# Weight preparation in the prologue of a fused cross-attention and FP4 feed-forward kernel, rearranged over the engines

## The diff under test

A block of weight rows is now one unit at full width (1408, or gate and up side by side, 1024) instead of two halves. VectorE does the whole rounding (two fused steps on the square of the values, then the scale); GpSimd has no part in it. A slot of VectorE's program ends the previous unit, divides the present one and begins the next, whose raw rows come through two buffers. For gate and up TensorE transposes the rounded f32 rows into two PSUM banks, transposes a bf16 copy made by ScalarE into a third bank, and subtracts that copy from the first two with a matmul by minus the identity; ScalarE copies both results into the weights' high and low halves. The transposes in a slot are those of the unit before. The single-turn loop for the last block is unrolled.

```diff
         plan = []
         for i in range(KC):
-            plan += [("quant", i), *attention_fills[2 * i], ("round", i), *down_fills(i - 1),
+            plan += [("unit", i), *attention_fills[2 * i], ("square", i), *down_fills(i - 1),
                      *attention_fills[2 * i + 1]]
-        plan += [("bias", None), *down_fills(KC - 1)]
-        fills = [entry for entry in plan if entry[0] not in ("quant", "round")]
+        plan += [("unit", KC), ("bias", None), ("square", KC), *down_fills(KC - 1)]
+        fills = [entry for entry in plan if entry[0] not in ("unit", "square")]
+        w_loaded = w0_loaded, w1_loaded
+        def unit_loaded(u):
+            return w_loaded[u % 2], sum(16 if v < KC else 32 for v in range(u % 2, u + 1, 2))
         def filled(group):
...
-            with eng.Fori(WOVEN + 1, IC) as i:
+            for i in range(WOVEN + 1, IC):
                 gate_up(i)
             weights_end()
...
         @block.sync
         def _(sp):
+            def unit_free(u):
+                at_least(sp, w_val, u - 1)
             def down_rows(i):
-                at_least(sp, w_val, 2 * i)
-                sp.dma_start(raw[:], w_down[i * P:(i + 1) * P, :]).then_inc(w_loaded, 16)
+                unit_free(i)
+                sp.dma_start(raw[:, i % 2], w_down[i * P:(i + 1) * P, :]).then_inc(w_loaded[i % 2], 16)
+            def gate_up_rows(i):
+                unit_free(i + KC)
+                rows = slice(i * P, (i + 1) * P)
+                sp.dma_start(raw[:, (i + KC) % 2, 0:D], w_gate[rows, :]).then_inc(w_loaded[(i + KC) % 2], 16)
+                sp.dma_start(raw[:, (i + KC) % 2, D:2 * D], w_up[rows, :]).then_inc(w_loaded[(i + KC) % 2], 16)
             def load_keys(b):
...
-            def weight_end(half, width, at, *hq_free):
-                cols = slice(half * width, (half + 1) * width)
-                pool.wait_ge(w_sum, at)
-                own.did(pool.tensor_tensor(hs[:, cols], hm[:, cols], hs[:, cols], ALU.subtract), w_sub, at)
-                own.after()
-                if hq_free:
-                    pool.wait_ge(*hq_free)
-                own.did(pool.tensor_tensor(blocks(hq[:, cols]), blocks(hs[:, cols]),
-                                           spread(w_sc[:, half], 3, width // FP4_BLOCK), ALU.mult), w_quant, at)
-            for i in range(KC):
-                for half in range(2):
-                    weight_end(half, HALF, 2 * i + half + 1,
-                               *((prep_ps, fills.index(("down", (i - 1, half + 1))) + 1) if i else ()))
-                if i == 0:
-                    pool.wait_ge(bias_loaded, 16 * 3)
-                    split_bv()
+            pool.wait_ge(bias_loaded, 16 * 3)
+            split_bv()
             own.restart()
-            for half in range(2):
-                weight_end(half, D, 2 * KC + half + 1)
             def gate_up(i):
-                for half in range(2):
-                    weight_end(half, D, 2 * i + 2 * KC + half + 1, w_ps, 2 * i - 1 + half)
+                pass
...
-                    pe.wait_ge(w_quant, 2 * i + (1 if m == 0 else 2))
+                    pe.wait_ge(w_quant, i + 1)
...
             pe.wait_ge(prep_lo, len(fills))
+            def rows_turned(i):
+                pe.wait_ge(w_quant, i + KC + 1)
+                at_least(pe, w_lo, i)
+                for half in range(2):
+                    for kc in range(KC):
+                        pe.matmul(rows_ps[half][:, kc * P:(kc + 1) * P],
+                                  hq[:, half * D + kc * P:half * D + (kc + 1) * P], ident[:], start=kc == 0, stop=False)
+                pe.wait_ge(w_high, i + 1)
+                at_least(pe, w_hi, i)
+                for k in range(2 * KC):
+                    ins = pe.transpose(rows_high_ps[:, k * P:(k + 1) * P], h_h[:, i % 2, k * P:(k + 1) * P], ident_b[:])
+                ins.then_inc(w_hi_ps, 1)
+                for half in range(2):
+                    for kc in range(KC):
+                        k = half * KC + kc
+                        ins = pe.matmul(rows_ps[half][:, kc * P:(kc + 1) * P], h_h[:, i % 2, k * P:(k + 1) * P],
+                                        minus_ident[:], start=False, stop=kc == KC - 1)
+                ins.then_inc(w_lo_ps, 1)
             def gate_up(i):
-                for half in range(2):
-                    pe.wait_ge(w_quant, 2 * i + 2 * KC + half + 1)
-                    at_least(pe, w_lo, 2 * i + half - 1)
-                    for kc in range(KC):
-                        ins = pe.transpose(rows_ps[half][:, kc * P:(kc + 1) * P],
-                                           hq[:, half * D + kc * P:half * D + (kc + 1) * P], ident[:])
-                    ins.then_inc(w_ps, 1)
+                rows_turned(i - 1)
             def weights_end():
-                pe.wait_ge(w_lo, 2 * IC)
-            gate_up(0)
+                rows_turned(IC - 1)
+                pe.wait_ge(w_lo, IC)
...
-            def weight_grid(half, width, at):
-                cols = slice(half * width, (half + 1) * width)
-                square(h_sq[:, cols], hv[:, cols], w_val, at, w_square)
-                act.wait_ge(w_square, at)
-                at_least(act, w_sub, at - 2)
-                act.activation(hm[:, cols], h_sq[:, cols], ACT.Identity, bias=GRID_BASE).then_inc(w_grid, 1)
+            def unit_square(u):
+                width = INNER if u < KC else 2 * D
+                square(h_sq[:, 0:width], hv[:, 0:width], w_val, u + 1, w_square)
-                if kind == "quant":
+                if kind == "unit":
-                if kind == "round":
-                    for half in range(2):
-                        weight_grid(half, HALF, 2 * what + half + 1)
+                if kind == "square":
+                    unit_square(what)
...
                 ins.then_inc(prep_hi, 1)
                 n += 1
-            def gate_up_high(i, half):
-                act.wait_ge(w_ps, 2 * i + half + 1)
-                act.copy(wguT[:, half, HI, :, bass.ds(i * P, P)],
-                         rows_ps[half][:].rearrange("p (k n) -> p k n", k=KC)).then_inc(w_hi, 1)
-            def gate_up(i, first=False):
-                if not first:
-                    gate_up_high(i - 1, 0)
-                for half in range(2):
-                    weight_grid(half, D, 2 * i + 2 * KC + half + 1)
-                if not first:
-                    gate_up_high(i - 1, 1)
+            def rows_cast(i):
+                act.wait_ge(w_quant, i + KC + 1)
+                at_least(act, w_lo_ps, i - 1)
+                act.copy(h_h[:, i % 2, 0:2 * D], hq[:, 0:2 * D]).then_inc(w_high, 1)
+            def rows_split(i):
+                cols = slice(i * P, (i + 1) * P)
+                act.wait_ge(w_hi_ps, i + 1)
+                act.copy(wguT[:, :, HI, :, cols], rows_high_ps.rearrange("p (h k n) -> p h k n", h=2, k=KC)).then_inc(w_hi, 1)
+                act.wait_ge(w_lo_ps, i + 1)
+                act.copy(wguT[:, :, LO, :, cols], psum[:, 0:2, :].rearrange("p h (k n) -> p h k n", k=KC)).then_inc(w_lo, 1)
+            def gate_up(i):
+                rows_cast(i - 1)
+                unit_square(i + KC)
+                rows_split(i - 1)
             act.wait_ge(kv_stored, 32)
             def weights_end():
-                gate_up_high(IC - 1, 0)
-                gate_up_high(IC - 1, 1)
-            gate_up(0, first=True)
+                rows_cast(IC - 1)
+                rows_split(IC - 1)
...
-            def weight_job(name, cols, divided, squared, done):
-                part = [t[:, cols] for t in (raw, hv, h_sq, hm, hs, hq)]
-                return Job(name, *part, w_sc[:, name], (cols.stop - cols.start) // FP4_BLOCK,
-                           divided, squared, done)
-            def weight_jobs(width, before):
-                return [weight_job(s, slice(s * width, (s + 1) * width),
-                                   *((sem, before + (s + 1)) for sem in (w_val, w_grid, w_sum)))
-                        for s in range(2)]
-            def weight_start(jobs, before):
-                at_least(dve, w_sum, before)
-                for step in (top, scale, inverse):
-                    for job in jobs:
-                        step(job)
-                for job in jobs:
-                    divide(job)
-            def weight_sum(job, before):
-                at_least(dve, w_quant, before - 1 + job.name)
-                result_scale(job)
-                dve.wait_ge(*job.squared)
-                own.did(dve.tensor_tensor(job.tot, job.mag, job.val, ALU.subtract), *job.done)
+            def unit_job(u):
+                width = INNER if u < KC else 2 * D
+                part = [t[:, 0:width] for t in (raw[:, u % 2], hv, h_sq, hs, hq)]
+                return Job("w", *part, w_sc[:, u % 2], width // FP4_BLOCK, (w_inverse, u + 1), (w_val, u + 1),
+                           (w_square, u + 1), (w_quant, u + 1))
+            def unit_begin(u):
+                if u < UNITS:
```

(84 more changed lines are left out.)

## What the kernel has to compute

```python
def fp4_quant_dequant(x):                 # blocks of 16 along the last dimension
    xb = x.reshape(..., n // 16, 16)
    scale = maximum(max(abs(xb)) / 6.0, 1e-12)
    xn = xb / scale
    return GRID[searchsorted(MID, abs(xn))] * sign(xn) * scale   # 0 .5 1 1.5 2 3 4 6

x = x + attention(layernorm(x), ctx, mask)          # x [4, 2048, 512], ctx [4, 77, 512], 16 heads
y = layernorm(x)
fp4_linear = lambda a, w: fp4_quant_dequant(a) @ fp4_quant_dequant(w).T
h = silu(fp4_linear(y, w_gate)) * fp4_linear(y, w_up)   # w_gate, w_up [1408, 512]
out = x + fp4_linear(h, w_down)                         # w_down [512, 1408]
```

## Where the time went without the edit

| | us |
|---|---|
| median of 3 runs | 2169.0 |
| profiled execution | 2174.64 |
| its span | 2172.8 |
| PE busy | 1977.6 (91%) |
| DVE busy | 1763.1 (81%) |
| ACT busy | 1150.7 (53%) |
| POOL busy | 523.7 (24%) |

### One profiled run, no edit

One profiled execution on the slowest core, in us unless ns is written; L12 is line 12 of the kernel. 1 busy time (PEld: TensorE's weight loads), 2 busy tenths in 40 slices (PEclk: granted clock), 3 DMA queues, 4 the chain that ended last, 5 costly groups with the idle time before them and its releaser, 6 DMA issues.

```text
span 2172.8 us, 62951 instructions
## 1 busy us (share of the span) xinstructions
PE 1977.6 (91%) x24960; PEld 1233.6 (57%) x24960; DVE 1763.1 (81%) x2676; ACT 1150.7 (53%) x2489; POOL 523.7 (24%) x524
## 2 busy tenths in 40 slices
PE   6333899999999999999999999999999999999987
PEld 4222555566566665666655666566665666656643
DVE  7767788888888888888888888888888888888873
ACT  4444555555555555555555555555556555555521
POOL 4543122212222222212222122221222212222110
PEclk9656999999999999999999999999999999999988
DMA  5222554565456654565555655456554565445642
GB/s 166 79 69 64 107 108 104 122 133 122 102 116 133 133 115 104 114 133 132 112 110 117 133 129 113 105 119 133 128 119 105 120 133 129 113 104 121 129 89 53
DMA packets 660741, 248.18 MB, mean 114 GB/s; under 512 B 612598, under 2 KB 613622, under 8 KB 660702
## 3 DMA queue, kind: packets, MB, share of 16 engines
q1 hardware_dynamic: 659118, 247.66, 51.8%
q10 hardware_dynamic: 1584, 0.01, 0.1%
HBM read 65.97 MB, written 34.82 MB: 46 GB/s over the span
## 4 chain that ended last, share of the span: by engine, by line
PE 19%; DVE 18%; SPq 17%; POOL 17%; issue 12%; DMA 11%; ACT 5%; POOLq 0%; DVEq 0%; ACTq 0%; another core or an unknown queue 0%
PE psum L607 12%; SPq L353 11%; DMA t_room<-halves 11%; POOL ln_rstd L502 5%; POOL ln_var_eps L500 4%; DVE h_room L884 4%; POOL ln_shift L504 4%; DVE neg_max L1046 3%; PE psum L536 3%; POOL h_room L475 2%; DVE h_room L1040 2%; DVE x_new L1061 2%; ACT q_room L819 2%; PE psum L652 2%; DVE p_h L852 2%
## 5 line engine op out<-in xcount | busy, mean ns | idle before, releaser
L607 PE MATMUL psum<-wguT,t_room 128*128 128x352 bf16 x6144 | 945.1, 314 | 48.1 <-DMA t_room<-halves 41.1
L607 PEld LDWEIGHTS psum<-wguT,t_room 128*128 128x128 bf16 x6144 | 598.2, 98 | 381.4 <-issue 41.5
L536 PE MATMUL psum<-wdT,ph_room 128*128 128x512 bf16 x2112 | 469.0, 381 | 12.9 <-DMA ph_room<-h_room 12.9
L500 POOL TENSOR_TENSOR ln_var_eps<-ln_mean_var,eps 128x1 f32<-128x1 f32 x128 | 103.6, 809 | 1433.6 <-DVE ln_mean_var L1010 999.5
L536 PEld LDWEIGHTS psum<-wdT,ph_room 128*128 128x128 bf16 x2112 | 207.2, 98 | 264.3 <-DMA ph_room<-h_room 13.7
L761 ACT ACTIVATE silu_g<-psum 128x352 f32<-128x352 f32 x256 | 118.8, 464 | 368.5 <-PE psum L607 362.5
L767 ACT ACTIVATE probs<-psum,neg_max 128x77 f32<-128x77 f32 x1024 | 244.2, 347 | 22.8 <-DVE neg_max L1046 22.8
L1046 DVE TENSOR_REDUCE neg_max<-psum 128x8 f32<-128x616 f32 x128 | 101.9, 798 | 145.6 <-PE psum L652 145.6
L536 PE MATMUL psum<-woT,t_room 128*128 128x512 bf16 x768 | 179.2, 384 | 11.8 <-DMA t_room<-halves 9.9
L536 PE MATMUL psum<-t_room,wqT 128*128 128x128 bf16 x3072 | 186.1, 221 | 0.9 <-issue 0.4
L536 PEld LDWEIGHTS psum<-t_room,wqT 128*128 128x128 bf16 x3072 | 176.4, 99 | 5.6 <-issue 0.6
(11 more groups left out here) (102 smaller groups left out, 2549.7 us busy)
## 6 DMA issues: line engine op xcount, KB each, us to landing
io_room<-in_x_dram SPq DMA_DIRECT2D x128, 256.0 KB, 3.0
x_scratch<-x_new SPq DMA_DIRECT2D x64, 256.0 KB
x_cur<-x_scratch SPq DMA_DIRECT2D x64, 256.0 KB, 2.7
out_dram<-io_room SPq DMA_DIRECT2D x64, 256.0 KB
t_room<-halves SPq DMA_TRANSPOSE x192, 3.4
raw<-in_L_ffn_w_down_dram SPq DMA_DIRECT2D x4, 704.0 KB, 4.2
raw<-in_L_ffn_w_gate_dram SPq DMA_DIRECT2D x11, 256.0 KB, 2.7
raw<-in_L_ffn_w_up_dram SPq DMA_DIRECT2D x11, 256.0 KB, 2.9
```

What stands on the lines that cost most here:

```text
L500: own.did(pool.tensor_tensor(var_eps, mean_var[:, 1:2], eps[:], ALU.add))
L536: ins = pe.matmul(dst, left(i), right(j), start=first and n == 0, stop=last and n == len(PRODUCTS) - 1)
L607: ins = pe.matmul(ps[:, 0:CW], xqT[:, i, kc, :], wguT[:, which, j, kc, cols], start=(kc == 0 and i == j), stop=(kc == KC - 1 and i == LO))
```

## Expected

The prediction took the prologue's chain through GpSimd, and TensorE's and ScalarE's places in the weight slots, to set the change. Its terms, 12 + 2 - 4 - 3, gave 7 us gained: 2162 us, range 2147 to 2176.

## Measured

| | before | after |
|---|---|---|
| median, us | 2169.45 (4 runs, 2167.74 to 2172.46) | 2188.6 (4 runs, 2187.01 to 2190.19) |
| profiled execution, us | 2174.64 | 2187.01 |
| its span, us | 2172.8 | 2185.2 |
| PE / DVE / ACT / POOL busy, us | 1977.6 / 1763.1 / 1150.7 / 523.7 | 1985.0 / 1766.0 / 1150.2 / 451.8 |

The account below looks back on a forecast made before the run.

Parts of the forecast that it names:

- The chain runs through GpSimd, and taking it out shortens the slots: Prologue: GpSimd's two rounding lines hold 35% of the chain from 0 to 215 us; it and VectorE seem to hold each other up.
- TensorE's wait shrinks from 10.9 to 7.5 us, 10 to 13 us in all: Weight slots: TensorE's transposes end 3.3 us sooner after VectorE's first step, leading at three or four of ten slots.
- VectorE's own slot shrinks from 7.1 to about 6.7 us, another 2: Weight slots in the prologue: VectorE's own work per slot gets shorter, gaining another 2 us.
- ScalarE's late copies cost some 4 us in all, net: "norm" and "first" points: normalisation starts 8.9 us after VectorE, not 5.4; about 3 us each where it leads.
- The w_down stretch is level: w_down blocks: VectorE takes on about 1.8 us a block and waits for the second load, but loses GpSimd's interference; level.
- GpSimd's interference: w_down stretch: VectorE is freed of being held up by GpSimd, offsetting its added work and wait; no separate size given.
- Loads: w_down stretch: VectorE waits for the second load ahead of its first fills; no separate size given.
- The last unit drains 2 to 4 us longer: End of the weight slots: the last unit passes through VectorE, ScalarE, TensorE and ScalarE again, 2 to 4 us more.
- The loop keeps its time: Loop after the prologue: the change touches only the prologue; the loop keeps its instructions and 30 us a tile.
- The strongest way to the other side: Slots: ScalarE's copies lead at seven of ten, TensorE's wait at two; 14 us lost, near 2183; slower by over 0.2% 0.23.

## Looking back

### Why the prediction was wrong

The measured time is 2188.6 us against 2169.45, 19 us slower, where about 7 us faster was forecast. The main cause is ScalarE's place in the ten weight slots: its two copies of gate and up's halves (1.01 and 1.02 us) stand at the end of the slot, behind TensorE's products for the same unit, and the normalisations and Q halves of the attention stand behind them in program order. Between VectorE's first statistics of x and the row maxima of the third tile's scores, the stretch that holds the slots, VectorE waited 29.7 us for ScalarE, before the change 11.8. With the copies alone moved to the start of the next slot it waited 6.8 us, and the kernel took 2169.83 us, ratio 0.9997 [0.9985, 1.0008]. A second loss, 10.4 us of VectorE's work and waits on w_down and the attention weights ahead of the first statistics, is left when the copies are moved; the gains of the slots then pay for it, which is why that kernel only draws level.

- "The chain runs through GpSimd, and taking it out shortens the slots": half right. GpSimd's two lines left the chain, where they held 35% of 0 to 215 us, and VectorE's steps took 1.22 us for 1024 columns each, where the subtraction beside GpSimd had averaged 1.05 us for 512. The stretch of the slots got longer all the same, from 136.99 to 147.24 us.
- "TensorE's wait shrinks from 10.9 to 7.5 us, 10 to 13 us in all": mis-sized; its terms add up to 3.4 us a slot (3.3 was written), and in the slot it shrank to 9.7, and VectorE's waits for TensorE in the stretch of the slots fell by 8.8 us (24.7 to 15.9). An f32 matmul by the identity was priced as an f32 transpose, 2.2 us for eight; it took 3.78 us. With transpose instructions in their place (so that the low half held only minus the high one) the eight took 1.97 us and the stretch of the slots fell from 147.24 to 133.74 us. The sixteen bf16 products took 1.9 us where 1.6 were estimated. The part of the third turn whose gain was named, that of the weave point "scores", did gain: from its row maxima to the residual sum 13.7 us instead of 17.3.
- "VectorE's own slot shrinks from 7.1 to about 6.7 us, another 2": in the slot it came to 6.9 us in most places and to 7.2 in the one read for the forecast, but VectorE's busy time in the stretch of the slots fell by 4.5 us (96.1 to 91.6), more than the 2 forecast.
- "ScalarE's late copies cost some 4 us in all, net": this is the step that failed. The mechanism was named and even its 8.9 us after VectorE's start (measured 10.7, the difference being TensorE's), but it was counted as leading in one or two slots. VectorE's waits for ScalarE grew by 17.9 us (11.8 to 29.7) in the stretch of the slots, and the chain of work that ended last passes through the copies in eight of the ten slots. From the first tile's statistics to its normalisation took 11.0 us instead of 6.8; from the second tile's statistics to the high half of the first tile's Q 11.7 instead of 7.3, of which 1.0 reached the scores; from the residual sum to the block maxima after the second normalisation 13.1 instead of 8.5. With the copies moved the last is 8.7 us, and all slots together take 21.7 us less than in the change, 11.5 us less than before it. So the gains of the slots were there, 11.5 us, and the order of work on ScalarE cost nearly twice as much. Undoing the low half's new way, with TensorE transposing only and VectorE subtracting, took back 10 us as well (2178.39 us): TensorE was then done 5.8 us and ScalarE 6.8 us into the slot.
- "The w_down stretch is level": wrong, it lost 10.4 us ahead of the first statistics of x, 7.1 of them VectorE's work and 3.2 its waits. Its work on a block grew by 2.4 us (9.0 against 6.6), not 1.8, four times, and it stood still for 7.85 us at the second block's rows, which the sum had named and not priced. GpSimd's interference, which was to pay for it, cost less than that in this stretch: in the third block of the kernel before both subtractions on VectorE took 0.89 us, with none of it. Taking the wait away brought the end of the prologue 3.5 us forward, leaving out one of the three rounding steps of these blocks 6.2 us; alone neither moved the total beyond its interval (ratios 1.008 and 1.0076 against 1.0087). Both on top of the moved copies gave 2163.38 us, ratio 0.9979 against 0.9997 with the copies alone, and brought the end of the prologue 7.2 us forward.
- Loads were in the sum for w_down only. In the stretch of the slots VectorE waited 6.9 us for rows and x instead of 1.2, and the moved copies left that as it was (7.4). No experiment took this loss away. Put together, 17.9 us more of waiting for ScalarE and 5.7 for loads, against 8.8 less for TensorE and 4.5 less of VectorE's own work, make the 10.2 us by which this stretch grew, to 0.1 us.
- "The last unit drains 2 to 4 us longer": near it. From the block maxima after the second normalisation to the reciprocals of the second tile's softmax sums, with the last two units between, it took 33.9 us instead of 29.9, though the slot "end" in that stretch was to gain.
- "The loop keeps its time": held by its code; from the third tile's maxima to the end the profiled executions took 1960.1 and 1951.9 us. Over eight kernels with the same loop that stretch lay between 1951.9 and 1960.8. Part of it goes with TensorE's clock in the last tile: the granted clock of the ten us that begin 60 us ahead of the end was 1.00 in the changed kernel and 0.66 in the one before, and from VectorE's last statistics of x to the end they took 75.1 and 78.5 us; the eight kernels took 74.8 and 75.1 us where it was 1.00, 77.1 where it was 0.83, and 78.1 to 80.0 where it was 0.66. Where the other 5 us come from, and why the clock fell in some and not in others, is open. So is whether the small gains in the first stretch are lost there: with the rounding step left out, the profiled execution was 6.2 us ahead at the third tile's maxima and then took 6.6 us more.
- The strongest way to the other side, ScalarE's copies leading at seven of the ten slots and 2183 us, was the right one in kind; what it lacked was the loss in the w_down stretch on top.

The page "SBUF — State Buffer" of the Trainium skill says, in "SBUF: two separate sides", that VectorE and GpSimd share one port pair under an exclusive lock, which a VectorE operation with two SBUF inputs contends for. The traces agree in both directions: GpSimd's small steps grew when VectorE took over the rounding (shown below), and in the kernel before VectorE's subtraction took 0.69 us ahead of GpSimd's and 1.41 us beside it:

```profile
170.71 0.69 DVE L926 TENSOR_TENSOR h_room<-h_room 128x512 f32<-128x512 f32 x1
...
171.49 1.27 POOL L475 TENSOR_TENSOR h_room<-h_room 128x512 f32<-128x512 f32 x1 [3.31 <-DVE h_room L926]
...
171.89 1.41 DVE L926 TENSOR_TENSOR h_room<-h_room 128x512 f32<-128x512 f32 x1 [0.39 <-ACT h_room L700]
```

### What to carry to other kernels

When a stage is moved between engines, write down for each engine not only the work but the instruction that stands behind it in program order, and price the time until that one may start: an engine at half load can cost more by where its last copy stands than relieving another engine gains. If a result is needed only many slots later, try its copies at the head of the next slot; here that took 19 us off a kernel of 2188.6. And price an operation by a row of the same kind of instruction, not of the same shape.

### What the runs showed of the hardware

- An f32 matmul of 128x128 by the identity costs about twice an f32 transpose of the same operands. Eight took 3.78 us against 1.97 us for eight transposes, both at a granted clock of 0.50, the 1.2 GHz level; in the trace the matmuls count 16 instructions, the transposes 8. (In the kernel before, four transposes took 1.11 us, so the factor lies between 1.7 and 1.9.) At the granted clock 1.00 (216.8 to 218.9 us, 2.4 GHz) the same eight matmuls took 2.02 us. The page "TensorE: Matmul & The Clock Gate" of the Trainium skill gives, under "Terms", a transpose mode that is 4 times faster for f32; the direction agrees, but the factor here is 1.9 at most, in products that each load their f32 operand.
- GpSimd's one-column steps of the layer norm stretch under VectorE's two-input steps. In the kernel before and in the changed one, the same three steps in the third turn:

```profile
135.26 0.19 POOL L500 TENSOR_TENSOR ln_var_eps<-ln_mean_var,eps 128x1 f32<-128x1 f32 x1 [5.14 <-DVE ln_mean_var L1010]
135.53 0.55 POOL L502 TENSOR_TENSOR ln_rstd<-ln_var_eps,minus_half 128x1 f32<-128x1 f32 x1
136.17 0.31 POOL L504 TENSOR_SCALAR ln_shift<-ln_mean_var,ln_rstd 128x1 f32<-128x1 f32 x1
```

```profile
149.67 1.07 POOL L494 TENSOR_TENSOR ln_var_eps<-ln_mean_var,eps 128x1 f32<-128x1 f32 x1 [43.17 <-DVE ln_mean_var L1001]
150.82 1.54 POOL L496 TENSOR_TENSOR ln_rstd<-ln_var_eps,minus_half 128x1 f32<-128x1 f32 x1
152.46 2.01 POOL L498 TENSOR_SCALAR ln_shift<-ln_mean_var,ln_rstd 128x1 f32<-128x1 f32 x1
```

  From the first's start to the last's end 4.8 us instead of 1.2. At 225.35 us of the changed kernel, with VectorE idle, the same steps took 0.19, 0.55 and 0.26 us again. In the changed kernel ScalarE came later still, so it cost nothing there. It did not lead with the copies moved either: in the third turn's second normalisation the last step then ended at 168.69 us, and ScalarE, still squaring, began at 169.64.
- One ScalarE instruction over two PSUM banks (1024 columns of f32, 1.02 us) is cheaper than two of 512 (0.58 each).
